# ScalarE's copy of the second head's transposed probabilities as two instructions, one for each PSUM bank

### What does this kernel compute?

```python
# x: (2, 1024, 256), H = 16 heads, K = 4 chosen, dh = 64
dist = softmax(mean(x @ Wr + br, axis=1))
top_vals, top_idx = top_k(dist, K)
Qk, Kk, Vk = the chosen heads of x @ Wq + bq, x @ Wk + bk, x @ Wv + bv, times their gates
scores = einsum('bksd,bktd->bkst', Qk, Kk) / sqrt(dh)
attn = softmax(scores)
out = einsum('bkst,bktd->bksd', attn, Vk)          # then @ Wo + bo
x = x + out
```

### Which lines change?

Where ScalarE waited for all eight transposes of a pair's second head and copied both banks of psP in one instruction, it now waits for a new semaphore that TensorE raises after the fourth transpose, copies the first bank, waits for the eighth, and copies the second. Each of the two copies raises e_pT_act, so the counts that TensorE waits for are doubled. VectorE's copy of the first head's transposes is as it was.

```diff
--- before.py
+++ after.py
@@ -256,7 +256,7 @@
             r_less r_exp r_hot16 r_rank_ps r_rows_ps r_rows_set r_expert_set r_in_block_set r_one_hot_set r_parts_set r_at_offset_set
             e_means e_logit_ps e_dist e_exp1 e_exp2 
             e_packed e_chosen_ps e_chosen e_v_sel e_q_sel e_k_sel_act e_k_sel_dve e_kT_ps e_k e_v_ps e_v
-            e_q_ps e_q e_s_ps e_mx e_neg e_p e_rsum e_rows e_rowsT_ps e_rowsT e_pT_ps
+            e_q_ps e_q e_s_ps e_mx e_neg e_p e_rsum e_rows e_rowsT_ps e_rowsT e_pT_ps e_pT_half
             e_pT_act e_pT_dve e_oT_ps e_oT e_y_ps e_xb e_x
             e_w_in e_small_in""".split()
         X3 = [sem(f"rows_in{i}") for i in range(2)]
@@ -754,10 +754,12 @@
 
             def pT_copy(t, r, j):
 
-                act.wait_ge(G["e_pT_ps"], t * RK + 2 * j + 2)
                 if r or j:
                     act.wait_ge(G["e_oT_ps"], 2 * t + j)
-                act.copy(probsT_e[:, 1], psP[:, :].rearrange("p (c n) -> p c n", c=TB)).then_inc(G["e_pT_act"], 1)
+                for half, (made, count) in enumerate(((G["e_pT_half"], 2 * t + j + 1), (G["e_pT_ps"], t * RK + 2 * j + 2))):
+                    act.wait_ge(made, count)
+                    act.copy(probsT_e[:, 1, half * TB // 2:(half + 1) * TB // 2],
+                             psP[:, half * 512:(half + 1) * 512].rearrange("p (c n) -> p c n", c=TB // 2)).then_inc(G["e_pT_act"], 1)
 
             def row_scaleT_copy(t, r):
                 act.wait_ge(G["e_rowsT_ps"], t + 1)
@@ -1570,16 +1572,18 @@
                 if k % 2:
                     pe.wait_ge(G["e_pT_dve"], 2 * t + k // 2 + 1)
                 elif r or k:
-                    pe.wait_ge(G["e_pT_act"], 2 * t + k // 2)
+                    pe.wait_ge(G["e_pT_act"], 4 * t + k)
                 for c in range(TB):
                     last = transpose(psP[:, c * P:(c + 1) * P], probs_e[:, k % 2, c * P:(c + 1) * P])
+                    if k % 2 and c == TB // 2 - 1:
+                        last.then_inc(G["e_pT_half"], 1)
                 last.then_inc(G["e_pT_ps"], 1)
 
             def o_make(t, r, j):
 
                 if j == 0 and r >= 1:
                     pe.wait_ge(G["e_oT"], t)
-                pe.wait_ge(G["e_pT_act"], 2 * t + j + 1)
+                pe.wait_ge(G["e_pT_act"], 4 * t + 2 * j + 2)
                 pe.wait_ge(G["e_pT_dve"], 2 * t + j + 1)
                 for c in range(TB):
                     for k in (2 * j, 2 * j + 1):
```

### Where does the old version spend its time?

One profiled execution on the slowest core, in us unless ns is written; L12 is line 12 of the kernel. 1 busy time (PEld: TensorE's weight loads), 2 busy tenths in 40 slices (PEclk: granted clock), 3 DMA queues, 4 the chain that ended last, 5 costly groups with the idle time before them and its releaser, 6 DMA issues.

```text
span 821.8 us, 17910 instructions
## 1 busy us (share of the span) xinstructions
PE 764.2 (93%) x6035; PEld 627.4 (76%) x6036; DVE 460.7 (56%) x1074; ACT 356.7 (43%) x724; POOL 296.1 (36%) x307
## 2 busy tenths in 40 slices
PE   7999888999999999999998999778999999999986
PEld 5677678899999999999886777545667776777765
DVE  4888976333333333333326899852556566555563
ACT  2666633333333333333312666542355555555552
POOL 2444412355555555555524888511000101001010
PEclk9999989999999999999999999979999999999999
DMA  8990084122212222212219577100000000000000
GB/s 243 389 340 2 6 263 164 27 39 38 33 32 38 38 38 38 32 33 38 38 20 211 114 199 177 22 2 1 1 7 8 14 6 14 7 8 13 6 14 14
DMA packets 74993, 56.02 MB, mean 68 GB/s; under 512 B 45712, under 2 KB 69856, under 8 KB 74816
## 3 DMA queue, kind: packets, MB, share of 16 engines
q1 hardware_dynamic: 66080, 45.06, 18.8%
q0 software_dynamic: 8736, 10.25, 8.0%
q10 hardware_dynamic: 128, 0.06, 0.0%
HBM read 43.79 MB, written 11.57 MB: 67 GB/s over the span
## 4 chain that ended last, share of the span: by engine, by line
PE 79%; DVE 10%; ACT 3%; issue 3%; POOL 2%; DMA 2%; DVEq 0%; ACTq 0%; POOLq 0%
PE psS L1438 16%; PE psB L1454 16%; PE psP L1238 10%; PE psB L1587 8%; PE psS L1558 7%; PE psB L1336 3%; PE psS L1328 3%; PE psA L1313 2%; ACT experts L760 2%; PE psA L1238 2%; PE psA L1602 2%; PE psS L1504 2%; PE psB L1238 2%; DVE experts L905 1%; DMA hn<-d_h,row_i 1%
## 5 line engine op out<-in xcount | busy, mean ns | idle before, releaser
L1438 PE MATMUL psS<-hT,kblk 128*128 128x128 f32 x1248 | 145.9, 275 | 1.3 <-issue 0.9
L1438 PEld LDWEIGHTS psS<-hT,kblk 128*128 128x128 f32 x1248 | 142.5, 192 | 1.8 <-issue 1.1
L1454 PE MATMUL psB<-experts,hid 128*128 x624 | 141.2, 380 | 0.8 <-DVE y_sb L1085 0.8
L1454 PEld LDWEIGHTS psB<-experts,hid 128*128 128x128 f32 x624 | 115.7, 190 | 15.2 <-issue 1.2
L1238 PEld LDWEIGHTS psP<-ident,experts 128*128 128x128 f32 x768 | 84.3, 141 | 34.1 <-issue 27.5
L1238 PE MATMUL psP<-ident,experts 128*128 128x128 f32 x768 | 102.6, 277 | 6.0 <-ACT experts L613 3.2
L530 POOL DMA_INDIRECT d_x<-y_sb,carry x39 | 63.2, 1620 | 120.4 <-DVE y_sb L1089 120.4
L304 ACT COPY kblk<-experts 128x1024 f32 x39 | 40.8, 1046 | 124.6 <-PE psS L1438 121.1
L574 POOL TENSOR_TENSOR experts<-experts 128x256 f32<-128x256 f32 x16 | 9.8, 612 | 228.3 <-DVE experts L1194 228.3
L304 DVE COPY kblk<-experts 128x1024 f32 x39 | 27.5, 704 | 109.6 <-PE psS L1438 108.7
L1179 DVE TENSOR_REDUCE experts<-psS 128x1 f32<-128x1024 f32 x64 | 78.0, 1220 | 10.0 <-PE psS L1558 10.0
(11 more groups left out here) (227 smaller groups left out, 1231.2 us busy)
## 6 DMA issues: line engine op xcount, KB each, us to landing
experts<-L_ffn_w SPq DMA_DIRECT2D x16, 1024.0 KB, 12.8
experts<-fside_Bx16xSxS SPq DMA_DIRECT2D x16, 512.0 KB, 4.4
d_h<-hid SPq DMA_DIRECT2D x8, 256.0 KB, 3.8
d_x<-X SPq DMA_DIRECT2D x8, 256.0 KB, 4.0
out<-X SPq DMA_DIRECT2D x16, 128.0 KB, 1.7
X<-x SPq DMA_DIRECT2D x1, 1536.0 KB, 9.6
X<-d_x SPq DMA_DIRECT2D x1, 1536.0 KB, 9.7
wqo<-laid_wqo SPq DMA_DIRECT2D x2, 512.0 KB, 5.7
```

Of the source, the lines that this page charges most:

```text
L1438: last = pe.matmul(psS[:, r % 2, f * P:(f + 1) * P], w1_now[:, c, f * P:(f + 1) * P], hT[:, r % 2, c, :], start=c == 0, stop=c == KC - 1)
L1454: last = pe.matmul(psB[:, 0:D], hid_T[:, r % 2, f, :], experts[:, bass.ds(e, 1), o:o + D].rearrange("p o n -> p (o n)"), start=f == 0, sto ...
```

### What were the times without the change?

| | |
|---|---|
| time, median of 3 runs | 823.17 us (821.09 to 824.29) |
| time of the profiled execution | 823.57 us |
| its span | 821.8 us |
| TensorE busy in the span | 764.2 us (93%) |
| VectorE busy | 460.7 us (56%) |
| ScalarE busy | 356.7 us (43%) |
| copies by ScalarE of psP (L760) | 32, 1012 ns each, from 588.5 to 812.1 us |
| chain that ended last, by engine | TensorE 79%, VectorE 10%, ScalarE 3% |
| share of L760 in that chain | 2% |

### What did the forecast say?

TensorE was taken to set the pace in the expert attention loop, waiting for ScalarE only at one copy. Gains of 7.0 and 0.3 us gave 823.2 - 7.3 = 815.9 us, taken as 816.3, range 813.8 to 820.3.

### Faster or slower?

The kernel now needs 0.79% less time.

| | before | after |
|---|---|---|
| time, median | 823.19 us (821.09 to 824.58, 6 runs) | 816.55 us (816.0 to 820.29, 6 runs) |
| time of the profiled execution | 823.57 us | 816.39 us |
| its span | 821.8 us | 814.7 us |
| TensorE busy | 764.2 us | 763.5 us |
| ScalarE busy | 356.7 us, 724 instructions | 361.7 us, 756 instructions |

The ratio of after to before is 0.9921, with a 95% interval of 0.9901 to 0.9942: the kernel became 0.8% faster, 6.6 us by the medians.

The account below looks back on a forecast made before the run.

Parts of the forecast that it names:

- What bounds the kernel: Expert attention loop: TensorE sets the pace; only ScalarE is also on its path, at the copy of a second head's transposes.
- How often: Value products in the attention loop: TensorE waits for ScalarE's copy 17 times for 32 copies, 12.8 us in all.
- What each wait loses: Value products start near 683.09 instead of 683.50: 0.41 us less for each of 17 waits, 7.0 us in all.
- copies that only just bind: Two or three ScalarE copies near the end, beyond the 17 waits, give perhaps 0.3 us more.
- the price of a half: ScalarE's copy of 128x512, by a straight line from copies of 372 and 1012 ns: about 0.585 us.
- the start of the first half: ScalarE's first copy can start after four transposes, near 681.93, where the transposes start at 681.30.
- the tile of the forecast: The place read in the profile: transposes start 681.30, copy 682.43, value products 683.50, after 0.65 us idle.
- What does not become the limit: ScalarE's following exponentials: second one's sum ends 685.83, TensorE's next scores start 686.64, 0.8 us later, twice the gain.
- The other side: Each half costs 1.0 us like the whole; second ends 0.5 us later 17 times, about 832 us; slower over 0.5%: 0.04.
- The number: Whole kernel: sum 815.9 us, taken as 816.3 us, range 813.8 to 820.3; faster by over 0.5%: 0.84.

### Why was the prediction right?

**What bounds the kernel.** The prediction said that TensorE sets the pace in the expert attention loop and that ScalarE's copy of a second head's transposes is the one place where it waits for ScalarE. Right. TensorE's busy time stayed at 764 us, its waits for that copy fell from 12.8 to 6.2 us, and the kernel went from 823.19 to 816.55 us. In the last tile VectorE is on TensorE's path too, with waits of 1.4 and 1.1 us, the same before and after. The main cause of the 6.6 us is that ScalarE starts copying the first bank after four transposes instead of eight: 0.69 to 0.75 us after the transposes begin instead of 1.10 to 1.21 us. With the copy split in two but both halves held back until the eighth transpose, the waits were 13.9 us and the kernel took 826.65 us, against 823.4 us for the kernel before beside it; none of the gain was left. The split is only the means; the earlier start is the gain.

**How often.** It counted 17 waits for 32 copies, nearly all in the second pair of a tile, where TensorE has only a query projection of 0.61 us to do between the transposes and the value products. Right: with the second pair's copies alone split, the attention loop kept 5.8 of the 7.1 us that the whole change saves there; with the first pair's alone, 0.9 us. In the first pair an output projection of 1.03 us stands ahead of the products as well, and the copy hides behind the two.

**What each wait loses.** It said 0.41 us for each of the 17 waits, 7.0 us in all, and 0.3 us more from copies that only just bind. The view of waits gives (12.8 - 6.2) / 17 = 0.39 us, 6.6 us in all. The copies that only just bind gave more than forecast: two idle stretches of TensorE of 0.28 us, ahead of the first pair's value products in the last two tiles, are gone, which is 0.6 us. Together 7.2 us, where 7.3 was forecast and the attention loop became 7.1 us shorter.

Inside this the price of a half was forecast well, at 0.585 us by a straight line through the copies of 128x256 and 128x1024 in the trace of before; it took 0.589 us. The Trainium skill, "ScalarE: Activation LUTs", What ACT_TABLE_LOAD costs, gives 0.833 ns for each column and an overlap of about 93 ns for back-to-back activations. For these copies out of PSUM the traces agree: (1012 - 589) / 512 = 0.83 ns for each column, and a pair took 1.07 us where twice 0.589 is 1.18, so the overlap is 0.11 us.

The term that was off is the start of the first half: forecast at 0.63 us after the transposes begin, measured at 0.69 to 0.75. ScalarE runs its two halves back to back, so it ends 1.76 to 1.82 us after the transposes' start, where 1.74 was forecast. And the forecast took one tile for all of them, one in which the single copy started 1.13 us after the transposes' start and TensorE then sat idle for 0.65 us. In ten of the 17 places the copy started at 1.20 or 1.21 us and TensorE was idle for 0.73 us. After the change all but the last two had 0.28 to 0.34 us. So the tile of the forecast gained 0.32 us, and others up to 0.45 us. The average came out near 0.41 because the two departures offset each other; that much of it is luck.

**What does not become the limit.** It said that the exponentials have 0.8 us in hand, twice what is gained. Right: after the change they still had 0.7 us. When the value products were also let start on the first half, the kernel took 808.63 us with no wait in the exponentials' place, but then only 0.3 us were left in hand.

**The other side.** The way to a slower kernel was that reading one bank beside TensorE's writes, or a fixed price, makes a half as dear as the whole, which would have meant about 832 us. In the changed kernel no copy of a half took over 593 ns.

**The number.** 816.3 us was forecast and 816.55 measured, and 816.47 in a second group of runs. The closeness is in part luck: four groups of runs of the same kernel before had medians from 823.2 to 825.2 us. Single runs of it move with the granted clock of TensorE, from 821.0 to 823.7 us at a mean clock of 0.986 to 827.2 to 827.8 us at 0.980 or 0.981. What the change itself does is better seen in the attention loop, by the 7.1 us above.

### What carries over to other kernels?

Where one engine waits for the evacuation of a PSUM tile that spans two banks, signal after the first bank and copy it while the second is filled; the gain is the earlier start, and it is worth something only at the places where the consumer runs out of other work. After such a split, look at which end of the copies binds: here it was the copying engine's own two instructions, so letting the consumer start on the first half was worth as much again (808.63 us, 7.9 us less than the change alone). To judge a change of under 1% that acts in one stage, compare the stage between two fixed instructions in the traces: here the difference between the two kernels came out at 7.0 and 7.1 us in two pairs of traces, while the medians of the whole kernel before moved by 2 us. Look at the granted clock in the stage as well: each kernel's own stretch was 1.4 to 1.5 us shorter the second time, because the clock did not fall in the last tile, and the difference held only because it had fallen in both first traces.

### What did the runs show of the hardware?

- The granted clock of TensorE falls from 2.4 to 1.2 GHz once between 112 and 132 us in every trace of these kernels, and again between 536 and 552 us. Where this first one comes differs by up to 7 us between kernels that have the same code there: near 113 us in the split that starts late and near 120 us in the changed kernel's first trace. Most of the 4 us between the starts of the next stage (145.5 against 141.3 us) is owed to it.
- Other falls come in some executions of a kernel and not in others. One between 560 and 568 us made the same 16 products take 5.41 us instead of 3.72.
- The last tile's value products, 32 of them, took 1.97 us where the granted clock over them was 1.00, and 3.27 to 3.43 us where it was 0.56 to 0.58.
- A ScalarE copy of 128x512 out of one PSUM bank took 586 to 593 ns in the changed kernel, where half of the copies run beside TensorE's writes to the other bank, and 586 to 592 ns in the split that starts late, where none does.
- A signal raised by the fourth of eight transposes reached ScalarE's copy 0.69 to 0.75 us after their start, one raised by the eighth 1.10 to 1.21 us after. About half of the 32 early starts came at 0.69 or 0.70 us and the others at 0.72 to 0.75; what makes the difference was not tried.
